# Eight small matmuls on zeros in every turn, and new orders for all engines, in a decoder layer on one core

**Profile.** One profiled execution on the slowest core, in us unless ns is written; L12 is line 12 of the kernel. 1 busy time (PEld: TensorE's weight loads), 2 busy tenths in 40 slices (PEclk: granted clock), 3 DMA queues, 4 the chain that ended last, 5 costly groups with the idle time before them and its releaser, 6 DMA issues.

```text
span 945.8 us, 19149 instructions
## 1 busy us (share of the span) xinstructions
PE 853.9 (90%) x6397; PEld 666.7 (70%) x6400; DVE 580.9 (61%) x1376; ACT 425.6 (45%) x833; POOL 349.9 (37%) x512
## 2 busy tenths in 40 slices
PE   2678999999999999999878889999999999999997
PEld 2565665666656666666544478978989899999996
DVE  5246767788777788777856255446445555454554
ACT  1122556655566555565444434333433334444342
POOL 4011114333553335543333443633734343333441
PEclk8655998989988889888886799999999999999999
DMA  6122220122211222212220033433434454434442
GB/s 205 26 60 74 77 76 27 54 78 77 78 36 51 71 77 78 59 37 61 78 82 3 24 117 127 135 116 129 143 130 147 126 185 140 141 133 133 133 135 97
DMA packets 62225, 88.89 MB, mean 94 GB/s; under 512 B 7296, under 2 KB 42320, under 8 KB 62160
## 3 DMA queue, kind: packets, MB, share of 16 engines
q1 hardware_dynamic: 62128, 88.03, 30.0%
q0 software_dynamic: 32, 0.02, 0.0%
HBM read 59.23 MB, written 2.38 MB: 65 GB/s over the span
## 4 chain that ended last, share of the span: by engine, by line
PE 73%; DVE 10%; issue 6%; ACT 5%; DMA 2%; SPq 2%; POOL 2%; DVEq 0%; ACTq 0%; POOLq 0%
PE bank L1070 21%; PE bank L1058 19%; PE bank L1001 6%; PE bank L916 4%; PE bank L930 4%; DVE xnegmax L732 2%; PE bank L897 2%; PE bank L886 2%; PE bank L971 2%; PE bank L907 2%; PE bank L951 2%; DMA XQK<-xmax_rows 1%; PE bank L937 1%; PE bank L1009 1%; PE bank L977 1%
## 5 line engine op out<-in xcount | busy, mean ns | idle before, releaser
L1070 PE MATMUL bank<-Q,K 128*128 128x256 f32 x1088 | 201.7, 283 | 4.9 <-DVE XQK L830 4.7
L807 DVE SCALAR_TENSOR_TENSOR xprobs<-bank,probs 128x512 f32<-128x512 f32 x136 | 93.9, 690 | 171.9 <-PE bank L1058 160.6
L1070 PEld LDWEIGHTS bank<-Q,K 128*128 128x128 f32 x1088 | 177.6, 191 | 18.6 <-issue 5.3
L536 ACT ACTIVATE xprobs<-bank 128x512 f32<-128x512 f32 x256 | 141.2, 596 | 87.1 <-PE bank L916 85.6
L586 ACT ACTIVATE K<-xprobs 128x512 fp32r<-128x512 f32 x136 | 86.0, 633 | 204.6 <-DVE xprobs L807 204.5
L732 DVE TENSOR_REDUCE xnegmax<-bank 128x2 f32<-128x512 f32 x256 | 165.5, 679 | 20.3 <-PE bank L907 20.3
L1070 PE MATMUL bank<-Q,XQK 128*128 128x256 f32 x544 | 153.9, 283 | 0.0
L1058 PE MATMUL bank<-x_hi,Q 128*128 128x512 f32 x544 | 149.7, 396 | 3.9 <-DVE logits L796 1.1
L464 POOL CAST Q<-w_sb 128x256 fp32r<-128x256 f32 x136 | 54.7, 402 | 211.7 <-PE bank L1070 206.1
L830 DVE TENSOR_TENSOR XQK<-xprobs,K 128x512 fp32r<-128x512 f32 x136 | 109.8, 807 | 10.1 <-ACT xprobs L587 10.1
L916 PE MATMUL bank<-XQK 32*128 32x256 f32 x512 | 103.0, 391 | 9.3 <-DMA XQK<-xmax_rows 5.6
(11 more groups left out here) (127 smaller groups left out, 1100.7 us busy)
## 6 DMA issues: line engine op xcount, KB each, us to landing
probs<-gates_dram SPq DMA_DIRECT2D x68, 512.0 KB, 3.8
w_sb<-experts SPq DMA_DIRECT2D x68, 256.0 KB, 2.7
XQK<-xqk_parts SPq DMA_DIRECT2D x48, 256.0 KB, 2.7
Q<-qk_hi SPq DMA_DIRECT2D x64, 64.0 KB, 2.7
K<-qk_hi SPq DMA_DIRECT2D x32, 128.0 KB, 3.1
ctx<-ctx_in SPq DMA_DIRECT2D x16, 128.0 KB, 2.3
Q<-qk_lo SPq DMA_DIRECT2D x32, 64.0 KB, 2.7
K<-qk_lo SPq DMA_DIRECT2D x16, 128.0 KB, 3.3
```

What stands on the lines that cost most here:

```text
L536: nc.scalar.activation(xprobs[:, :, n, :], exp_ring[slot][:].rearrange("p (k t) -> p k t", k=NX), ACT.Exp, scale=XSCALE).then_inc(x2c_done, 1)
L807: nc.vector.scalar_tensor_tensor(out=act1[u], in0=bank[4 + u][:], scalar=0.0, in1=groot[side][:, blk, :], op0=ALU.max, op1=ALU.mult).then_ ...
L1070: mm = pe.matmul(bank[tile // 2][:, (tile % 2) * D:(tile % 2 + 1) * D], r(a[u][:, t * P:(t + 1) * P]), r(w[side][:, 2:4, :]), start=False, ...
```

**Starting point.**

| What | Before |
|---|---|
| time, median of 3 (lowest to highest) | 943.82 us (943.32 to 952.73) |
| the profiled execution's own time | 948.08 us |
| its span in the trace | 945.8 us |
| TensorE busy, share of the span | 90% |
| VectorE busy | 61% |
| ScalarE busy | 45% |
| GpSimd busy | 37% |
| mean granted TensorE clock, all of the span | 0.901 |
| granted clock, 0 to 125 us | 0.71 |
| granted clock, 125 to 475 us | 0.88 |
| granted clock, 475 to 550 us | 0.80 |
| granted clock, 600 to 945 us | 1.00 |

**Reference program.**

```python
x = x + self_attention(layernorm(x))            # 16 heads of 16, softmax over 128 keys
x = x + cross_attention(layernorm(x), context)  # 16 heads of 8 over the token axis, softmax over 256 keys
x = x + moe(layernorm(x))                       # 32 experts 256->128->256, relu squared, six of them
                                                # chosen per token, plus two shared ones
```

**Modification.** A new step, `warm`, stands eight times in TensorE's list. It multiplies a bfloat16 matrix of zeros by 512 columns of zeros and writes the result to the bank of `pv` and `xpv`; nothing reads it. It waits until the bank's previous content has been copied out. All five lists are laid out anew: they begin at another step (so that the lags after `@` mostly are greater by one), and the steps stand in another order. No other work is added or left out. TensorE's list is shown in full, of the others only the beginning.

```diff
     "PE": """
-    x2c 4 @4, x1c 3 @3, x2c 5 @4, qk 0 @1, x2c 6 @4, x1c 4 @3, x1c 5 @3, x2c 7 @4, xpv 0 @4, x1c 6 @3, x2c 8 @4,
-    x1c 7 @3, x2c 9 @4, xpv 1 @4, p2 0 @2, v @1, p2 1 @2, qk 1 @1, p2 2 @2, qk 2 @1, qk 3 @1, p2 3 @2, pv 0 @2,
-    pv 1 @2, pv 2 @2, pv 3 @2, x2c 10 @4, x1c 8 @3, x2c 11 @4, norm @2, x1c 9 @3, x1c 10 @3, x2c 12 @4, x1c 11 @3,
-    attnT @2, x2c 13 @4, wo @2, x1c 12 @3, x2c 14 @4, x2c 15 @4, x1c 13 @3, xpv 2 @4, x1c 14 @3, x1c 15 @3, gT @6,
-    xqk @2, xv @3, xpv 3 @4, xmT @3, xnorm 0 @4, p1 0 @1, p1 1 @1, xnorm 1 @4, x3T @5, p1 2 @1, logits @5, xattnT @4,
-    p1 3 @1, xT @0, x2c 0 @3, x2c 1 @3, y @4, x2c 2 @3, x1c 0 @2, x1c 1 @2, x1c 2 @2, x2c 3 @3, mT @1
+    x1c 9 @4, pv 0 @3, pv 1 @3, pv 2 @3, pv 3 @3, x1c 10 @4, x2c 8 @5, x2c 9 @5, norm @3, x1c 11 @4, x1c 12 @4,
+    x2c 10 @5, x1c 13 @4, warm 0 @4, attnT @3, x2c 11 @5, x2c 12 @5, x1c 14 @4, wo @3, x1c 15 @4, x2c 13 @5, v @2,
+    x2c 14 @5, x2c 15 @5, warm 1 @4, xqk @3, xpv 2 @5, xpv 3 @5, gT @7, p1 0 @2, xmT @4, xv @4, p1 1 @2, warm 2 @4,
+    xnorm 0 @5, p1 2 @2, xnorm 1 @5, x3T @6, p1 3 @2, warm 3 @4, logits @6, xattnT @5, warm 4 @4, x2c 0 @4, x2c 1 @4,
+    y @5, xT @1, warm 5 @4, x2c 2 @4, x1c 0 @3, x1c 1 @3, x1c 2 @3, x2c 3 @4, warm 6 @4, mT @2, warm 7 @4, x2c 4 @4,
+    x1c 3 @3, x2c 5 @4, xpv 0 @4, x2c 6 @4, x2c 7 @4, x1c 4 @3, x1c 5 @3, x1c 6 @3, qk 0 @1, p2 0 @2, qk 1 @1,
+    p2 1 @2, qk 2 @1, qk 3 @1, p2 2 @2, p2 3 @2, xpv 1 @4, x1c 7 @3, x1c 8 @3
     """,
     "DVE": """
-    gates 7 @6, ln1s @0, gates 8 @6, ln3a @5, gates 9 @6, gates 10 @6, gates 11 @6, gates 12 @6, gates 13 @6,
...
+    gates 13 @7, gates 14 @7, x1c 6 @4, gates 15 @7, qk @2, x1c 7 @4, x1c 8 @4, x1c 9 @4, x1c 10 @4, rsum @3,
...
     "ACT": """
-    x3T @5, xattnT @4, xT @0, logits @5, x2c 0 @3, x2c 1 @3, x2c 2 @3, x2c 3 @3, mT @1, x2c 4 @3, x2c 5 @3, x2c 6 @3,
...
+    xpv 1 @5, p2 3 @3, qk @2, pv @3, x2c 8 @5, x2c 9 @5, x2c 10 @5, x2c 11 @5, x2c 12 @5, x2c 13 @5, x2c 14 @5,
...
     "Pool": """
-    root 3 @6, ln2a @2, x3T @6, ln1a @0, ln3a @4, x_bo @1, root 0 @5, root 1 @5, qk @0, root 2 @5
+    root 1 @7, ln2a @3, root 2 @7, root 3 @7, ln3a @6, ln1a @0, x_bo @2, root 0 @6, qk @1, x3T @6
     """,
     "SP": """
-    max @1, q_rows @0, k_rows @0, x_reset @1, xv @2, x_rows @1, xmax @2, gT @5
+    gT @7, k_rows @1, q_rows @1, x_rows @2, xmax @3, x_reset @2, xv @3, max @1
     """,
...
-        if name in ("p1", "x1c", "p2", "x2c"):
+        if name in ("p1", "x1c", "p2", "x2c", "warm"):
             return name, n
...
             fill = fill_of(name, n) + (b,)
-            if fill not in bank_of:
+            if name == "warm":
+                filled_before[fill] = fills["pv"][-1] if fills["pv"] else None
+            elif fill not in bank_of:
...
+                elif name == "warm":
+
+                    if b == 0:
+                        pe.wait_ge(consts_set, 2)
+                    bank_free(pe, b, name, n)
+                    pe.matmul(pv_bank[:], zeros[:, 0:P], zeros[:], start=True, stop=True)
```

More of the change, by code:

```diff
@@ L29 @@
+    y @5, xT @1, warm 5 @4, x2c 2 @4, x1c 0 @3, x1c 1 @3, x1c 2 @3, x2c 3 @4, warm 6 @4, mT @2, warm 7 @4, x2c 4 @4,
+    x1c 3 @3, x2c 5 @4, xpv 0 @4, x2c 6 @4, x2c 7 @4, x1c 4 @3, x1c 5 @3, x1c 6 @3, qk 0 @1, p2 0 @2, qk 1 @1,
+    p2 1 @2, qk 2 @1, qk 3 @1, p2 2 @2, p2 3 @2, xpv 1 @4, x1c 7 @3, x1c 8 @3
     """,
     "DVE": """
-    gates 7 @6, ln1s @0, gates 8 @6, ln3a @5, gates 9 @6, gates 10 @6, gates 11 @6, gates 12 @6, gates 13 @6,
-    gates 14 @6, gates 15 @6, qk @1, ln1a @0, x1c 6 @3, x1c 7 @3, x1c 8 @3, rsum @2, norm @2, x1c 9 @3, attnT @2,
@@ new lines @@
+    norm @3, x1c 11 @4, attnT @3, x1c 12 @4, ln1b @1, wo @3, ln2s @3, ln2a @3, x1c 13 @4, ln2b @3, x1c 14 @4,
+    x1c 15 @4, ln1s @0, xqk @3, ln3s @6, ln3a @6, p1 0 @2, xmT @4, ln3b @6, xrsum 0 @5, xnorm 0 @5, p1 1 @2,
+    xrsum 1 @5, xnorm 1 @5, p1 2 @2, logits @6, p1 3 @2, gates 0 @6, gates 1 @6, gates 2 @6, gates 3 @6, y @5,
+    gates 4 @6, x1c 0 @3, x1c 1 @3, mT @2, x1c 2 @3, ln1a @0, x1c 3 @3, gates 5 @6, gates 6 @6, gates 7 @6,
+    gates 8 @6, gates 9 @6, gates 10 @6, x1c 4 @3, gates 11 @6, gates 12 @6, x1c 5 @3
@@ L37 @@
     """,
     "ACT": """
-    x3T @5, xattnT @4, xT @0, logits @5, x2c 0 @3, x2c 1 @3, x2c 2 @3, x2c 3 @3, mT @1, x2c 4 @3, x2c 5 @3, x2c 6 @3,
-    x2c 7 @3, x2c 8 @3, x2c 9 @3, xpv 1 @3, p2 0 @1, p2 1 @1, p2 2 @1, v @0, p2 3 @1, qk @0, pv @1, x2c 10 @3,
-    x2c 11 @3, x2c 12 @3, x2c 13 @3, x2c 14 @3, x2c 15 @3, gT @5, xqk @1, xv @2, xpv 3 @3, xmT @2
+    xpv 1 @5, p2 3 @3, qk @2, pv @3, x2c 8 @5, x2c 9 @5, x2c 10 @5, x2c 11 @5, x2c 12 @5, x2c 13 @5, x2c 14 @5,
+    x2c 15 @5, xqk @3, v @2, gT @7, xpv 3 @5, xmT @4, xv @4, x3T @6, xattnT @5, logits @6, x2c 0 @4, x2c 1 @4,
@@ L42 @@
+    x2c 2 @4, x2c 3 @4, mT @2, x2c 4 @4, x2c 5 @4, xT @1, x2c 6 @4, x2c 7 @4, p2 0 @2, p2 1 @2, p2 2 @2
     """,
     "Pool": """
-    root 3 @6, ln2a @2, x3T @6, ln1a @0, ln3a @4, x_bo @1, root 0 @5, root 1 @5, qk @0, root 2 @5
+    root 1 @7, ln2a @3, root 2 @7, root 3 @7, ln3a @6, ln1a @0, x_bo @2, root 0 @6, qk @1, x3T @6
     """,
     "SP": """
-    max @1, q_rows @0, k_rows @0, x_reset @1, xv @2, x_rows @1, xmax @2, gT @5
+    gT @7, k_rows @1, q_rows @1, x_rows @2, xmax @3, x_reset @2, xv @3, max @1
```

**Estimate beforehand.** TensorE was taken to bound the attention turns: 2.6 us of clock gain less 0.9 us for zeros is 1.7 us a turn, 1.1 if a quarter of dips stay; over some 14 turns 943.8 - 19, about 925 us, range 900 to 950.

**Effect.** Faster: a run takes 3.3% less time than it did.

The changed kernel took 914.85 us (median of 4 runs, 913.78 to 918.34) against 946.38 us for the kernel before on the same chip (median of 4 runs). The ratio is 0.9665, 95% interval 0.9603 to 0.9726: 31.5 us faster. The profiled execution of the changed kernel took 918.34 us, with a span of 915.9 us.

A forecast was written before the change was run, and what follows sets the result against it.

The forecast's parts named there:

- The price of the clock: Attention turns: from the mean clock of 0.88 to full gains at most 2.6 us of some 29 a turn.
- two kinds of turns: Attention turns of the kernel before: about 28.3 us at granted clock 0.92, 30.02 us at 0.84, same 247 instructions.
- the step of 1.75 us: Attention turns: a step of 0.08 in TensorE's granted clock is worth about 1.75 us a turn.
- The price of the zeros: Attention turns: eight zero matmuls add 0.9 us a turn, half of their time falling into TensorE's idle gaps.
- the 1.85 us: Attention turns: time of eight zero matmuls a turn, scaled from six matmuls of 512 columns in 1.39 us.
- The share of half-clock stretches that stay: Attention turns: if a quarter of the dips stay, the net gain is about 1.1 us a turn, not 1.7.
- The way to the other side: Attention turns: zeros don't hold the clock or new order makes TensorE wait; about 970 us; slower by over 1%: chance 0.2.
- The sum: Whole kernel: 1.1 to 1.7 us over some 14 turns, 15 to 24 us, mean 19; 943.8 - 19, about 925 us.

**Why the prediction was right, and which terms were mis-sized.**

**The direction and its mechanism were right.** The forecast was about 925 us (19 us faster), because the zero matmuls keep TensorE's clock from falling; measured were 914.85 us, 31.5 us faster. That the clock is the main cause is shown: before, every turn of the pipeline had a stretch at half clock (0.50 in windows of 1 us) and took 29.0 us on average; after, the granted clock is 1.00 from 100 to 425 us and a turn there takes 26.9 us. With the old orders and the zero matmuls alone the clock was full in these turns as well and they took 27.5 us: 1.56 of the 2.1 us that a turn gained came with the zeros alone. With the new orders alone eight of twelve turns were at full clock and took 26.1 to 26.9 us, one with a short half-clock stretch took 27.6 us, and the three with a full one 29.3 to 29.7 us.

**The two parts overlap.** The zeros alone brought the kernel to 935.69 us, 11.4 us less than before, and the new orders alone to 929.77 us, 17.3 us less; the two together gave 31.5 us. That looks like a plain sum, but the profiled executions (one of each kernel) show that it isn't. In us, by the first and the last of the 14 marks that the step `wo`, the output projection of the self attention, leaves in the chain that ended last:

| Kernel | to the first mark | the 13 turns between | after the last mark | span |
|---|---|---|---|---|
| before | 103.3 | 377.3 | 465.3 | 945.8 |
| zeros in the old orders | 103.8 | 355.3 | 472.5 | 931.6 |
| new orders without zeros | 96.8 | 359.3 | 469.1 | 925.2 |
| changed | 98.7 | 351.3 | 465.9 | 915.9 |

In the 13 turns the zeros alone gained 22.0 us, the new orders alone 18.0 us, and both together 25.9 us: each of them removes most of the same half-clock stretches. The zeros alone then lost 7.2 us after the last mark, where TensorE ran at half clock from 474.7 to 522.5 us, and the new orders alone lost 3.9 us there. Why the clock of these ends differs so is not shown.

**The price of the clock was sized well, with some luck.** From two kinds of turns, at 0.92 and 0.84, the forecast put a half-clock stretch at about 2.6 us a turn above full clock. In the kernel with the new orders and no zeros, turns with such a stretch are 2.4 to 2.8 us longer than those without. But the two kinds came from the mark at which the turns were cut: the step `qk` falls into the half-clock stretches themselves and parts them unequally. Cut at `wo`, two turns that follow each other in the kernel before have the same clock and still differ by 0.9 us (from and to; length; TensorE, its weight loads, VectorE, ScalarE and GpSimd busy; granted clock, DMA share, GB/s):

```profile
306.28:335.59 29.31, 27.11 (x246) 18.53 (x246) 23.08 (x68) 16.78 (x36) 11.88 (x15) 0.88 0.23 63
335.59:364.03 28.44, 26.66 (x247) 18.51 (x247) 23.09 (x68) 16.60 (x36) 11.89 (x15) 0.88 0.23 65
```

So turns of the kernel before differ by more than their share of half clock, and the step of 1.75 us from which the forecast worked need not be the clock's alone.

**The price of the zeros was mis-sized.** The forecast charged each turn 0.9 us, on the estimate that only half of the 1.85 us falls into gaps. In the new orders it is nothing: 26.87 us without the zeros and 26.9 with them, both at full clock. At full clock VectorE sets the pace of the stretch into which most of them were put, and they stand in TensorE's waits. That room is limited, and the place counts: a second set of eight costs 0.48 us a turn, and eight in a row ahead of the cross attention's projection, where TensorE waits for no longer than 0.6 us, cost 0.97 us. In the old orders the charge may well have been right: if a half-clock stretch costs there the 2.4 to 2.8 us that it costs in the new ones, the zeros took 0.8 to 1.2 us of it back. That is an estimate; no old turn ran at full clock without zeros.

**The worth of the new orders was left out.** The forecast gave them nothing but a risk. At full clock and with the same eight zeros a turn takes 27.5 us in the old orders and 26.9 in the new, 0.6 us. Two waits of the old orders are seen by name at full clock: the transpose of the cross attention's maxima waits 0.5 us a turn for VectorE's `xqk_parts`, and that of the self attention's result 0.3 us for `attn`. In the changed kernel neither is there. Other waits differ too, and the 0.6 us has not been traced wait by wait. The orders also bring the gain at the beginning, which the forecast didn't have: the first mark comes 4.6 us earlier in the changed kernel and 6.5 us earlier with the new orders alone, but not with the zeros alone.

**The share of half-clock stretches that stay was too high.** The forecast reckoned with up to a quarter; of the 13 turns of the changed kernel only the last has one, and takes 28.9 us.

**The way to the other side did not come about.** It was that zeros would not hold the clock, or that the new orders would make TensorE wait, at about 970 us. The first is refuted by the old orders with zeros, at a clock of 1.00 in the middle; the second by the new orders' own turns, which at full clock take 26.9 us with the zeros and without.

**The sum.** The forecast had 1.1 to 1.7 us for each of 14 turns. The 13 turns between the marks took 377.3 us before and 351.3 us after: 25.9 us, 2.0 us a turn. Another 4.6 us came before the first mark; the rest of the kernel, with the experts at full clock before and after, gave nothing (465.3 and 465.9 us).

**What to carry to other kernels.**

Look at TensorE's granted clock by stretches before believing its busy share: in the middle of the kernel before it was 92% busy (322.11 of 350 us) at a granted clock of 0.88, and in the changed one 96% at 1.00, with turns 2.1 us shorter. Matmuls on zeros that nobody reads can pay for themselves if they stand where TensorE would wait anyway, spread over the thin part of the loop; the test of their price is to leave them out and compare turns that are at full clock in both kernels. When two parts of a change work on the same loss, as the zeros and the orders do here, compare stretch by stretch: the whole times of the kernels with one part each add up here only because both lose time elsewhere. Put in one heap on the critical chain the same matmuls cost 0.97 us a turn here, and the clock still fell.

**What the runs showed of the hardware that was not expected.**

The clock falls without a long wait. Windows of 1 us of TensorE in the kernel with the new orders and no zeros (length, busy and instructions, granted clock, DMA share, GB/s):

```profile
270.00:271.00 1.00, 0.40 (x5) 1.00 0.11 36
271.00:272.00 1.00, 1.00 (x9) 1.00 0.00 0
272.00:273.00 1.00, 0.99 (x11) 1.00 0.00 0
273.00:274.00 1.00, 0.92 (x6) 0.62 0.00 0
274.00:275.00 1.00, 1.00 (x11) 0.50 0.00 0
...
279.00:280.00 1.00, 1.00 (x6) 0.50 0.08 16
280.00:281.00 1.00, 1.00 (x11) 0.97 0.00 0
```

The same part of the turn in the changed kernel:

```profile
243.00:244.00 1.00, 0.95 (x9) 1.00 0.20 56
244.00:245.00 1.00, 1.00 (x9) 1.00 0.36 108
...
246.00:247.00 1.00, 1.00 (x14) 1.00 0.00 0
```

In the first, TensorE was 0.40, 1.00 and 0.99 busy in the three microseconds ahead of the fall, and the clock went from its upper level (1.00, 2.4 GHz) to the lower (0.50, 1.2 GHz) all the same, for some 6.8 us (273.24 to 280.06 us by the mixtures in the windows at both ends). The longest waits of a matmul in that turn were 0.6 us, one for a transfer and one for VectorE. In the two turns of the kernel before from 293.65 to 351.22 us no matmul waited for longer than 0.5 us for another engine, or at all for a transfer, and the clock fell in each. The Trainium skill, "TensorE: Matmul & The Clock Gate", section "HAM oscillation — how this bites in real kernels", explains falls that recur in each round of a loop by waits on DMA between bursts. Its section "A second HAM failure mode: psum-queue depth-cycling" tells of another kernel in which short idle times between groups of matmuls do it. With waits of at most 0.5 us and none for a transfer, the two turns of the kernel before agree with the second and not with the first.

Two more things were not expected: matmuls whose operands are all zeros count for the clock (1.00 in the old orders with zeros, 0.84 to 0.92 without), and where they stand counts as much as how many there are (eight spread: no fall from 100 to 425 us; the same eight in one place: a granted clock of 0.95 from 125 to 425 us, against 0.96 without them).
